# Edge sums from 32 weight columns in alternating groups of output rows, and wide matmuls on an unread bank

**Trace summary.** One profiled execution on the slowest core, in us unless ns is written; L12 is line 12 of the kernel. 1 busy time (PEld: TensorE's weight loads), 2 busy tenths in 40 slices (PEclk: granted clock), 3 DMA queues, 4 the chain that ended last, 5 costly groups with the idle time before them and its releaser, 6 DMA issues. The chain is left out here.

```text
span 9846.3 us, 184764 instructions
## 1 busy us (share of the span) xinstructions
PE 8247.4 (84%) x57917; PEld 6640.0 (67%) x57917; DVE 4283.9 (44%) x11616; ACT 2405.8 (24%) x6454; POOL 4007.2 (41%) x4226
## 2 busy tenths in 40 slices
PE   6878888878888886988898898888884888989988
PEld 4666666656666665767777777767773746767766
DVE  4333333323333334555555555555555862222222
ACT  2111111111111113444444444444440020000000
POOL 2444444435555544444444444444430004444443
PEclk9777777778777776666656666666677956787887
DMA  2222222223333332222222222222224603333332
GB/s 61 72 77 79 77 80 78 75 72 92 88 92 91 87 79 60 57 59 58 57 56 57 57 56 58 58 58 57 58 52 119 168 14 78 82 81 81 86 85 70
DMA packets 735107, 719.47 MB, mean 73 GB/s; under 512 B 248938, under 2 KB 594266, under 8 KB 734338
## 3 DMA queue, kind: packets, MB, share of 16 engines
q1 hardware_dynamic: 546818, 396.43, 14.4%
q0 software_dynamic: 188160, 321.38, 13.3%
HBM read 557.59 MB, written 159.75 MB: 73 GB/s over the span
## 5 line engine op out<-in xcount | busy, mean ns | idle before, releaser
L892 POOL DMA_INDIRECT l_edge_g<-node_table,l_edge_idx x2352 | 2282.0, 970 | 2228.7 <-issue 1671.2
L939 PE MATMUL l_edge_win_ps<-l_edge_hot,l_edge_prod 128*128 128x40 f32 (+2 forms) x14112 | 1877.8, 298 | 319.4 <-issue 205.3
L939 PEld LDWEIGHTS l_edge_win_ps<-l_edge_hot,l_edge_prod 128*128 128x128 f32 (+2 forms) x14112 | 1709.3, 185 | 586.0 <-issue 529.2
L1851 POOL DMA_INDIRECT att_g<-node_table,att_ends x784 | 775.5, 989 | 1814.8 <-issue 1774.0
L957 ACT ACTIVATE l_edge_h<-l_edge_h_ps 128x256 f32<-128x256 f32 (+1 forms) x784 | 343.0, 437 | 4428.2 <-PE l_edge_h_ps L913 2169.7
L1873 PE MATMUL att_turn<-ident,sums_T 128*128 128x128 f32 (+1 forms) x4704 | 1035.6, 387 | 298.7 <-ACT att_score L2002 161.6
L752 DVE TENSOR_TENSOR sums_T<-sums_T,l_edge_win_ps 128x160 f32 x588 | 189.2, 322 | 2374.6 <-remote 1275.2
L1873 PEld LDWEIGHTS att_turn<-ident,sums_T 128*128 128x128 f32 (+1 forms) x4704 | 786.6, 196 | 524.3 <-issue 205.1
L943 PE MATMUL l_edge_win_ps<-l_edge_hot,l_edge_prod 128*32 128x40 f32 x14112 | 819.7, 227 | 152.4 <-issue 151.4
L993 DVE TENSOR_TENSOR l_edge_prod<-l_edge_w_ps,l_edge_g 128x512 f32<-128x512 f32 x588 | 406.0, 690 | 1110.2 <-PE l_edge_w_ps L920 570.6
L1853 POOL DMA_INDIRECT att_g_dst<-node_table,att_ends x784 | 758.8, 968 | 262.9 <-issue 262.9
(11 more groups left out here) (272 smaller groups left out, 11370.8 us busy)
## 6 DMA issues: line engine op xcount, KB each, us to landing
l_edge_hot<-hot_tiles SPq DMA_DIRECT2D x392, 320.0 KB
hot_tiles<-l_edge_hot SPq DMA_DIRECT2D x196, 320.0 KB
l_messages<-att_rows SPq DMA_DIRECT2D x196, 320.0 KB, 2.5
sum_msg<-l_messages SPq DMA_DIRECT2D x196, 320.0 KB, 3.6
l_edge_g<-node_table,l_edge_idx POOLq DMA_INDIRECT x2352
att_ea<-in_edge_attr_T SPq DMA_DIRECT2D x196, 64.0 KB
att_g<-node_table,att_ends POOLq DMA_INDIRECT x784
att_g_dst<-node_table,att_ends POOLq DMA_INDIRECT x784
```

Source lines behind the costliest of these rows:

```text
L892: pool.indirect_dma_start(g[s][:, t, :], None, rows_of, bass.IndirectOffsetOnAxis(idx[s][:, t:t + 1], 0)).then_inc(fetched[s], 16)
L939: nc.tensor.matmul(at, q[:, t, lo:lo + width], to[:, t, kinds, :], start=t == 0, stop=t == TG - 1)
L1851: pool.indirect_dma_start(g[s][:, t, :], None, table[2], bass.IndirectOffsetOnAxis(ends[s][:, t:t + 1], 0)).then_inc(fetched[s], 16)
```

**Starting point.**

| what | value |
|---|---|
| time, median of 3 runs | 9862.69 us (9834.89 to 9865.29) |
| profiled execution, its own time | 9850.37 us |
| span of its profile | 9846.3 us |
| TensorE matmul busy | 8247.4 us (84%), 57,917 records |
| TensorE weight load busy | 6640.0 us (67%) |
| VectorE busy | 4283.9 us (44%) |
| GpSimd busy | 4007.2 us (41%) |
| ScalarE busy | 2405.8 us (24%) |
| mean granted TensorE clock | 0.725 |

**Computes.**

```python
# for every edge, with s, v the mapped row of its source node, y0, y1 its four attributes,
# w = the edge's 192 weights from a small network:  w_ss (64), w_sv (64), w_vs (32), w_vv (32)
mid_s = concat([w_ss * s * y0,            w_vv * dot(v, y1) / sqrt(3)])        # 96
mid_v = concat([w_sv * s (x) y1,          w_vs * v * y0])                      # 96 x 3
sum_s = segment_sum(mid_s, dst);  sum_v = segment_sum(mid_v, dst)              # over the edges of a node
x     = x + coef * (sum_s @ Ws, sum_v @ Wv)
```

**Patch.** The sums of a group are made by matmuls that all have 32 weight columns and write 32 of the 128 output rows; a group of 512 edges has 40 of them instead of 24. Neighbouring matmuls write different blocks of 32 output rows. The dot products' sums move from output rows 64 to 95 to rows 96 to 127, and the maps that read them (`w2`) follow, with 128 weight rows in place of 96. Besides, six matmuls of 512 columns on a bank that nobody reads, or that is overwritten, are put into `node_pass` and `post_l2`, at the third tile.

```diff
@@ node_pass
+                spare_ps = psum(ctx, f"{tag}_spare_ps", [P, 512])
...
                         def step(i, s, r):
+                            if isinstance(i, int) and i == 2:
+                                warm_up(spare_ps, dst_rel)
                             if live(i, NT):
@@ 
-        def warm_up(bank):
+        def warm_up(bank, moving=x):
             for _ in range(6):
-                nc.tensor.matmul(bank[:, 0:512], ident[:, :], x[:, 0:512])
+                nc.tensor.matmul(bank[:, 0:512], ident[:, :], moving[:, 0:512])
@@ edge_stream, tensor
                                 win, W, q, to = win_ps, EDGE_WIN, prod[s2], hot[(s - lag) % H]
-                                sums = [(win[:, 0:W], S0, P, slice(0, 1)), (win[0:SC, W:(1 + XYZ) * W], S1, SC, slice(1, 1 + XYZ)),
-                                        (win[SC:MID, W:2 * W], V0 + 2 * VC, VC, slice(0, 1))]
-                                for at, lo, width, kinds in sums:
-                                    for t in range(TG):
-                                        nc.tensor.matmul(at, q[:, t, lo:lo + width], to[:, t, kinds, :], start=t == 0, stop=t == TG - 1)
-                                for c in range(XYZ):
-                                    lo = V3 + c * VC
-                                    for t in range(TG):
-                                        ins = nc.tensor.matmul(win[SC:MID, 2 * W:3 * W], q[:, t, lo:lo + VC], to[:, t, 1 + c, :],
-                                                               start=c + t == 0, stop=c + t == XYZ + TG - 2)
+                                def add(n, block, t, lo, kind, kinds=1, opens=False):
+                                    return nc.tensor.matmul(win[n * VC:(n + 1) * VC, block * W:(block + kinds) * W],
+                                                            q[:, t, lo:lo + VC], to[:, t, kind:kind + kinds, :],
+                                                            start=opens, stop=True, skip_group_check=True)
+                                for t in range(TG):
+                                    for n in range(2):
+                                        add(n, 1, t, S1 + n * VC, 1, XYZ, opens=t == 0)
+                                for t in range(TG):
+                                    add(3, 2, t, V3, 1, opens=t == 0)
+                                    add(0, 0, t, S0, 0)
+                                    add(3, 2, t, V3 + VC, 2)
+                                    add(1, 0, t, S0 + VC, 0)
+                                    add(3, 2, t, V3 + 2 * VC, 3)
+                                    add(2, 0, t, V0, 0, opens=t == 0)
+                                    add(3, 0, t, V0 + VC, 0)
+                                    ins = add(2, 1, t, V0 + 2 * VC, 0)
                                 ins.then_inc(summed, 1)
@@ Tail.post_sums
-                nc.tensor.matmul(whole, self.sums[0:MID, 2, :], self.w2[0:MID, :], start=False, stop=False)
+                nc.tensor.matmul(whole, self.sums[:, 2, :], self.w2[:, :], start=False, stop=False)
@@ post_l2, tensor
                         def step(i, s, r):
+                            if isinstance(i, int) and i == 2:
+                                warm_up(ps[3][:, 0, :], dst_rel)
```

More of the change, by code:

```diff
@@ L1108, in load_last @@
                 sp.wait_ge(self.w_zeroed, 4)
-                for w, rows in ((self.w0, slice(0, SC)), (self.w2, slice(SC, MID))):
-                    sp.dma_start(w[rows, 0:1], A[first][rows, :]).then_inc(self.w_loaded, 16)
-                    sp.dma_start(w[rows, 1:1 + SC], A[scalars][rows, :]).then_inc(self.w_loaded, 16)
+                for w, rows, at in ((self.w0, slice(0, SC), slice(0, SC)), (self.w2, slice(SC, MID), slice(MID, P))):
+                    sp.dma_start(w[at, 0:1], A[first][rows, :]).then_inc(self.w_loaded, 16)
+                    sp.dma_start(w[at, 1:1 + SC], A[scalars][rows, :]).then_inc(self.w_loaded, 16)
                 sp.dma_start(self.top[0:MID, :], A[vectors]).then_inc(self.w_loaded, 16)
@@ L1121, in place_last @@
             def place_last(self, dve):
-                rows = self.w2[SC:MID, 0:1 + SC]
-                nc.vector.tensor_scalar(rows, rows, row_scale[SC:MID, 0:1], None, ALU.mult).then_inc(self.w_ready, 1)
+                rows = self.w2[MID:P, 0:1 + SC]
+                nc.vector.tensor_scalar(rows, rows, 3.0 ** -0.5, None, ALU.mult).then_inc(self.w_ready, 1)
                 dve.wait_ge(self.w_zeroed, 4)
@@ L1387, in make @@
                 self.coef = sbuf(ctx, f"{tag}_tail_coef", [P, 2, NT])
-                self.w_in = sbuf(ctx, f"{tag}_tail_w_in", [P, 544])
+                self.w_in = sbuf(ctx, f"{tag}_tail_w_in", [P, 608])
                 self.multiplied = sem(ctx, f"{tag}_tail_multiplied")
                 self.stored = sem(ctx, f"{tag}_tail_stored")
[L1392 to L1395, removed]
+            T = {"L3_gnn_Ws_l2_a": 0, "L3_gnn_Ws_l2_c": P, "L3_gnn_Wv_l2_a": 2 * P, "L3_gnn_Wv_l2_c": 3 * P}
+            L = {"L3_gnn_Ws_l3": (4 * P, SC), "L3_gnn_Wv_l3": (4 * P + SC, VC)}
+            OUTS = [("L3_gnn_Ws_l2_a", "L3_gnn_Ws_l3", 0), ("L3_gnn_Ws_l2_c", "L3_gnn_Ws_l3", SC),
+                    ("L3_gnn_Wv_l2_a", "L3_gnn_Wv_l3", 2 * SC), ("L3_gnn_Wv_l2_c", "L3_gnn_Wv_l3", 2 * SC + VC)]
             def sp_load(self, sp):
@@ L1399, in sp_load @@
                     sp.dma_start(self.w_in[0:MID, at:at + MID], A[n + "_T"]).then_inc(self.w_loaded, 16)
-                for n in ("L3_gnn_Wv_l2_a", "L3_gnn_Wv_l2_c"):
+                for n in self.T:
                     at = self.T[n] + MID
@@ L1406, in pe_prep @@
             def pe_prep(self, pe):
-                pe.wait_ge(self.w_loaded, 16 * 8)
-                for l2, l3, at, rows in self.OUTS:
+                pe.wait_ge(self.w_loaded, 16 * 10)
+                for l2, l3, at in self.OUTS:
                     src, width = self.L[l3]
-                    ins = nc.tensor.matmul(self.post_ps[0:rows, at:at + width], self.w_in[0:MID, self.T[l2]:self.T[l2] + rows],
+                    ins = nc.tensor.matmul(self.post_ps[:, at:at + width], self.w_in[0:MID, self.T[l2]:self.T[l2] + P],
                                            self.w_in[0:MID, src:src + width])
@@ L1433, in dve_maps @@
                 nc.vector.tensor_copy(both[0:SC, :, 0:SC], scalars[0:SC]).then_inc(self.w_ready, 1)
-                nc.vector.tensor_scalar(third[SC:MID, :, 0:SC], scalars[SC:MID], row_scale[SC:MID, 0:1], None, ALU.mult).then_inc(self.w_ready, 1)
+                nc.vector.tensor_scalar(third[MID:P, :, 0:SC], scalars[MID:P], 3.0 ** -0.5, None, ALU.mult).then_inc(self.w_ready, 1)
             def pe(self, pe, i, s, r):
```

**Effect.** Change in run time: +5.7%.

The kernel became slower: 10387.81 us (median of 10 runs, 10309.01 to 10424.95) against 9829.23 us (10 runs, 9775.79 to 9865.29), a ratio of 1.0568 [1.0532, 1.0604], or 559 us more. The profiled execution took 10292.61 us, a little less than any of the timed ones, with a span of 10289.8 us; so the two profiles lie 443.5 us apart, and sums over the traces are to be set beside that number. The mean granted TensorE clock fell from 0.725 to 0.680.

The account below looks back on a forecast made before the run. The prediction took TensorE to bound the edge streams. Saving 1.48 us for each of 588 groups (870 us), plus 20 us from the wide matmuls, it forecast 8970 us, between 8500 and 9500, with chance 0.86 of faster.

Parts of the forecast that it names:

- TensorE sets the pace, so time taken from it shortens the step nearly one for one.: Edge streams: TensorE, busy 810 of 1000 and 716 of 800 us, sets the pace; gathers, products and window addition run beside.
- Different groups of output rows overlap; two at a time give 3.25 us for each group's sums instead of 4.73.: Edge-stream sums: 80 records overlapping two at a time take half of 6.5 us, saving 1.48 us per group, 870 us.
- The granted clock may move either way.: Edge streams: TensorE's granted clock, 0.78 and 0.82 in the two stretches, may rise or fall, which widens the range.
- The map with 128 weight rows instead of 96 costs nothing visible.: Maps reading the moved dot-product sums: 128 instead of 96 weight rows add no visible time.
- The wide matmuls gain some 20 us.: Node passes and message-sum map: the wide matmuls touch some 200 us, with 20 us of gain allowed.
- The strongest way to the other side: no overlap, 10,910 us.: Edge-stream sums: a matmul's two records share their group, so neighbours do not overlap; 6.5 us per group; slower overall: chance 0.09.
- a pace of 58 ns for each record, whatever its group: Edge-stream sums: 58 ns per record whatever its output rows, leaving the time about unchanged; within 0.3%: chance 0.05.

**Why the prediction was wrong.**

The main cause of the slowdown: while the indirect DMAs of the gathers run, TensorE starts the small matmuls of the sums late, and the change gives it 80 quick records for each group of edges (each matmul leaves two in the trace) where it had 48 slower ones. The gaps between them grew by 1223 us, more than the 941 us that the new sums saved, and the granted clock fell besides. Three pairs of runs show that the gathers make the difference. Without the gathers (their rows loaded by one plain DMA for each group) the change makes the kernel 703 us faster, from 8138.01 to 7434.84 us; with them it makes it 559 us slower, from 9829.23 to 10387.81. With the indirect DMAs kept at 4 bytes a row instead of 640, the changed kernel takes 10394.8 us, as with the full rows. And 32 small records more in each group of the kernel before cost 988.6 us with the gathers (52.5 ns for each record) and 0.2 us without.

Step by step:

- **"TensorE sets the pace, so time taken from it shortens the step nearly one for one."** This step failed. It read the busy share (810 of 1000 us) as the limit and the gathers as work beside it. Part of that pace hung on the indirect DMAs: beside them TensorE stood idle without a visible wait, and its clock was lower. Taking the gathers away made the kernel before 17% faster (9840.68 to 8138.01 us), though GpSimd had been busy only half of the stretch of the second stream; with them gone TensorE was busy 999 of 1000 us of the first stream at a granted clock of 1.00. The sign was in the rows that the prediction used: 357 us of idle time ahead of the sums that ended in "issue", in a stage where TensorE was thought to be short of time. It gave them no price. They became 1056 us.
- **"Different groups of output rows overlap; two at a time give 3.25 us for each group's sums instead of 4.73."** Right in kind, and too careful. At full clock and without gathers the 80 records take 1.72 us for each group, against 3.08 us for the 48 before: 22 and 64 ns a record. Under the gathers the new sums without their gaps took 2.50 us, against 4.10, which is a gain of 941 us on 588 groups; the prediction had 870. So this term held, though the rows that it was read from (eight records in 0.66 us, where one lasts 357 ns) don't show it: records on one block of output rows, too, last 227 ns and come 58 ns apart. The Trainium skill, "TensorE: Matmul & The Clock Gate", Part 3, says that small matmuls on different 32 x 32 tiles of the array run at once. This case agrees for blocks of 32 columns: without gathers, records of 32 weight columns that move 40 start 36 ns apart on one block, and 19 ns on the mean where the change alternates the blocks (its last 40 records).
- **What the sum left out.** The gaps between the records of one group's sums grew from 0.34 to 2.42 us, 1223 us in all, which turns the gain of 941 us into a loss of 282. The trace of the changed kernel shows them: a group starts with 35 records in 1.1 us, then one to four at a time come about 0.7 us apart for nearly 8 us, during the gathers and until 1.6 us after the last of them is made, then 27 in 1.1 us.
- **"The granted clock may move either way."** It fell, from 0.78 to 0.64 in the second stream and from 0.82 to 0.70 in the third, and that is the other part of the loss: matmuls that the change doesn't touch took longer, the edge weights 1002 us instead of 805, the hidden layer 699 instead of 561; the maps of the finished nodes, of which one has more weight rows, took 437 instead of 342. TensorE's work in these stretches was broken by more idle time (busy 740 of 1000 us instead of 810). That it fell because of the gaps isn't shown: with some matmuls of 64 columns the changed kernel had nearly no gaps (0.18 us for each group) and TensorE idled for 222 of 6379 us, and yet the clock of its streams was lower still, 0.54, 0.50 and 0.68. Shown is that it is 0.98 to 1.00 in stretches of the first and third stream, with either form of the sums, once the gathers are gone.
- **"The map with 128 weight rows instead of 96 costs nothing visible."** It holds. Without the gathers, where the clock is the same, its two shapes took 46.5 and 34.3 us with 96 weight rows, and 46.4 and 34.4 us with 128.
- **"The wide matmuls gain some 20 us."** The right direction. In the first node pass the two records of a map of 192 columns took 1.01 us in front of the six wide matmuls and 0.59 us right behind them, and the first stream's sums began 37 us earlier. The stretch between the second stream and the third shrank by 22 us; that this comes of the wide matmuls isn't shown, since no run has them alone.
- **"The strongest way to the other side: no overlap, 10,910 us."** The time landed on that side, but not by that way. The prediction also named a pace of 58 ns for each record, whatever its group; a price like it does exist, 52.5 ns, but it hangs on the gathers and not on the output rows, and it isn't constant: 32 records x 588 x 52.5 ns less the 703 us gained would be 285 us of loss, and 559 were measured.

What stays open: whether GpSimd's making of the indirect DMAs or the handling of their packets holds TensorE back, and by what way; what lowers the clock beside the gathers; and how the 274 us between 285 and 559 divide between gaps and clock. None of it was tried.

**What to carry to other kernels.**

Idle time that ends in "issue" in front of an engine's small instructions can be a price per instruction, as it was here; before cutting a stage's matmuls into more and smaller ones, look whether that idle time is there, and what another engine does in just those microseconds. Where indirect DMAs run beside TensorE, count its records as well as its busy time: here 32 small ones more for each group cost 52.5 ns each. And the larger gain may lie elsewhere than in the sums: the kernel before was 17% faster without its gathers, a bound and not a plan, since rows 0 to 511 took the place of the rows chosen by index.

**What the runs showed of the hardware.**

Indirect DMAs from GpSimd slow TensorE, though a gather fetches the rows of a later group. The slowdown comes late and goes late. Over the three streams of the changed kernel (a run is a row of indirect DMAs less than 1 us apart) TensorE started, for each microsecond of sums, 23.5 records in the first 2 us of a run, 14.7 between 2 and 4 us, 9.1 between 4 and 6, and 3.6 after that; behind the end of a run it was still 4.7 in the first half microsecond and 10.7 in the second, and 27 to 31 from 1 us on. In the kernel before it was 11.8, 14.4, 12.4 and 4.8 within a run, so there only the part after 6 us stands out.

The gaps grow with the pace at which the records would start without them. With 9.5 records for each microsecond (56 records, some with 64 columns) they were 0.18 us for each group, with 11.7 (the 48 before) 0.34, with 17.7 (the 48 and 32 small ones) 1.31, and with 32 (the 80 of the change) 2.42. The four kernels differ in their clock too.

The bytes don't matter: 10,388 us where the indirect DMAs move rows of 640 bytes, 10,395 where they move 4 bytes a row and plain DMAs bring the rows. The Trainium skill, "SBUF — State Buffer", "Who interferes with whom", says that DMA never contends with a compute engine. For the plain DMAs this case agrees: with them alone the changed kernel moved 152 GB/s in the first stream with no gaps in its sums, and took 7435 us.

Different blocks of output rows overlap while the number of weight columns stays the same; a change of that number costs in itself. With 32 columns everywhere 80 records took 1.91 us at full clock. With matmuls of 64 columns among those of 32, 56 records took 4.25 us, with steps of 132 to 196 ns wherever 64 and 32 follow each other, also between disjoint rows, and that kernel took 11026.08 us against 9842.21. In the kernel before without gathers the steps from 128 to 64 and from 64 to 32 columns were 213 and 196 ns, against 112 and 103 ns between neighbours of 128 and of 64.
